# First level of the score matrix handled at the head of VectorE's order, its diagonal written by ScalarE, router matmuls joined

## The diff under test

- VectorE begins a step with the decay of level 0. It copies level 0 through its mask after the first two of the four low parts (`low_part`) of the transposed input, and no longer writes the diagonal.
- ScalarE writes the diagonal of the pair's blocks at the end of the step before, in eight activations that scale the identity.
- In the unit loop each level's decay and masked copy stand ahead of the convolution of the same index, and no longer behind it.
- The cross-block parts are computed after units 12, 13, 14 and 15, one each.
- The high and low parts of the router weights lie in one matrix, at columns 0 and 32, so that two matmuls for each half of the features take the place of three. The matrix `both` adds the two results when the logits are turned.

```diff
 NO_TOKEN = 1 << 20
+LOW = 32
...
 SCORES_AT = {2 * (l - 1): l for l in range(1, LEVELS)}
-CROSS_AT = {13: (0,), 14: (1,), 15: (2, 3)}
+CROSS_AT = {12: 0, 13: 1, 14: 2, 15: 3}
 TOT_AT = [2 * L - (2 * L >> l) for l in range(LEVELS + 1)]
...
         res = sb("res", [P, QB, DM])
-        lgt = sb("lgt", [E, 2, L])
+        lgt = sb("lgt", [LOW + E, 2, L])
         lg = sb("lg", [P, QB, E])
...
         wout_lo = sb("wout_lo", [P, CD, DM], F32R)
-        gate_hi = sb("gate_hi", [P, KD, P], F32R)
-        gate_lo = sb("gate_lo", [P, KD, P], F32R)
+        gate_two = sb("gate_two", [P, KD, P], F32R)
+        gate_hi = gate_two[:, :, 0:E]
+        gate_lo = gate_two[:, :, LOW:LOW + E]
         masks = sb("masks", [P, LEVELS * P // 2], U8)
...
         a_neg = sb("a_neg", [P, DS])
-        gb = sb("gb", [E, 1])
+        gb = sb("gb", [LOW + E, 1])
+        both = sb("both", [LOW + E, E])
...
             sp_eng.dma_start(xn[0][:, :, 0:DM], x_pair[0]).then_inc(x_loaded[0], 16)
-            small = [(ident[:, :], ident_d), (rows[:, :], rows_d), (a_neg[:, :], a_row), (gb[:, :], gate_b),
+            small = [(ident[:, :], ident_d), (rows[:, :], rows_d), (a_neg[:, :], a_row), (gb[:, :], gate_b), (both[:, :], both_d),
                      (convs[:, :, :], conv.rearrange("(c p) n -> p c n", p=P)),
...
                 for k in range(KD):
-                    for wi, xi in ((gate_hi, xt_hi), (gate_hi, xt_lo), (gate_lo, xt_hi)):
-                        ins = pe.matmul(ps[:, :], wi[:, k, :], xi[:, k, ab, :], start=(n == 0), stop=(n == 3 * KD - 1))
+                    for xi in (xt_hi, xt_lo):
+                        ins = pe.matmul(ps[:, :], gate_two[:, k, :], xi[:, k, ab, :], start=(n == 0), stop=(n == 2 * KD - 1))
                         n += 1
...
                     ins = pe.matmul(ps[:, q * E:(q + 1) * E], lgt[:, q // KB, q % KB * P:(q % KB + 1) * P],
-                                    ident[0:E, 0:E], start=True, stop=True)
+                                    both[:, :], start=True, stop=True)
                 ins.then_inc(stage_full, 1)
...
                     if do_cd and u in CROSS_AT:
-                        for part in CROSS_AT[u]:
-                            cross(n, part)
+                        cross(n, CROSS_AT[u])
                 if do_cd:
...
-            pe.wait_ge(small_loaded, 16 * 6)
+            pe.wait_ge(small_loaded, 16 * 7)
             step(Pair(0, -1), True, False)
...
+            def clear_gm(m):
+
+                act.wait_ge(wout_split, 2)
+                act.wait_ge(large_ready, 1)
+                after(act, diag_ready, m.count(1, 1))
+                after(act, yout_full, m.plus(-1).count(YOUT, 2 * CD))
+                for ab in range(2):
+                    for j in range(KB):
+                        ins = act.activation(gm[:, ab, j * L:j * L + P], ident[:, :], ACT.Copy,
+                                             scale=diag[:, 2 * j + ab:2 * j + ab + 1])
+                ins.then_inc(gm_cleared, 1)
+
             def step(n, do_ab, do_cd):
...
                     high_part(m, 2), high_part(m, 3)
-                    units(m, range(14))
-                for part, us in enumerate((range(14, 15), range(15, 16))):
+                    units(m, range(13))
+                for u in range(13, 16):
                     if do_cd:
-                        cross_copy(n, part)
+                        cross_copy(n, CROSS_AT[u - 1])
                     if do_ab:
-                        units(m, us)
-                if do_cd:
-                    cross_copy(n, 2)
+                        units(m, [u])
                 if do_ab:
...
                     for ab in range(2):
-                        staged(m, B_LOGIT + ab, lgt[:, ab, :], bank(m, B_LOGIT + ab)[0:E, :], ACT.Identity, bias=gb[:, :])
+                        staged(m, B_LOGIT + ab, lgt[:, ab, :], bank(m, B_LOGIT + ab)[0:LOW + E, :], ACT.Identity, bias=gb[:, :])
                 if do_cd:
...
                     staged(m, B_RANK, rk[:, :], bank(m, B_RANK)[:, 0:2 * E])
-
-            act.wait_ge(small_loaded, 16 * 6)
+                    clear_gm(m)
+
+            act.wait_ge(small_loaded, 16 * 7)
             act.activation(a_neg[:, :], a_neg[:, :], ACT.Exp).then_inc(a_exp, 1)
...
-            def clear_gm(n, ab):
-
-                if ab == 0:
-                    dve.wait_ge(wout_split, 2)
-                    after(dve, diag_ready, n.count(1, 1))
-                after(dve, yout_full, n.plus(-1).count(YOUT, (ab + 1) * CD))
-                for j in range(KB):
-                    ins = dve.tensor_scalar(gm[:, ab, j * L:j * L + P], ident[:, :], diag[:, 2 * j + ab:2 * j + ab + 1],
-                                            None, ALU.mult)
-                ins.then_inc(gm_cleared, 1)
-
             def mask_level(n, l):
...
                 else:
-                    after(dve, gm_cleared, n.count(2, 2))
+                    after(dve, gm_cleared, n.count(1, 1))
                 dve.wait_ge(large_ready, 1)
...
                 m, l = n.plus(1), n.plus(2)
+                if do_cd:
+                    next_decay(n, 0)
                 if do_ab:
...
                 if do_cd:
-                    clear_gm(n, 0), clear_gm(n, 1)
+                    mask_level(n, 0)
                 if do_ab:
                     low_part(m, 2), low_part(m, 3)
-                if do_cd:
-                    next_decay(n, 0)
-                    mask_level(n, 0)
                 for u in range(16):
-                    if do_cd and u - 1 in SCORES_AT:
-                        next_decay(n, SCORES_AT[u - 1])
-                        if SCORES_AT[u - 1] == LEVELS - 1:
+                    if do_cd and u in SCORES_AT:
+                        next_decay(n, SCORES_AT[u])
+                        if SCORES_AT[u] == LEVELS - 1:
                             scale_between(n)
-                        mask_level(n, SCORES_AT[u - 1])
+                        mask_level(n, SCORES_AT[u])
                     if do_ab:
...
-            dve.memset(gate_hi[:, :, :].bitcast(F32), 0.0)
-            dve.memset(gate_lo[:, :, :].bitcast(F32), 0.0).then_inc(table_step, 1)
-            dve.wait_ge(small_loaded, 16 * 6)
+            dve.memset(gate_two[:, :, :].bitcast(F32), 0.0).then_inc(table_step, 1)
+            dve.wait_ge(small_loaded, 16 * 7)
             dve.wait_ge(table_step, 1)
-            dve.tensor_copy(gate_hi[:, :, 0:E], g_stage)
+            dve.tensor_copy(gate_hi, g_stage)
             dve.tensor_copy(base[:, :], base0).then_inc(table_step, 1)
             dve.wait_ge(table_step, 2)
-            dve.tensor_tensor(gate_lo[:, :, 0:E], g_stage, gate_hi[:, :, 0:E].bitcast(F32), ALU.subtract)
+            dve.tensor_tensor(gate_lo, g_stage, gate_hi.bitcast(F32), ALU.subtract)
             dve.wait_ge(a_exp, 1)
...
         "gate_w": np.asarray(L0_ffn_gate_w),
-        "gate_b": np.asarray(L0_ffn_gate_b)[:, None],
+        "gate_b": np.concatenate([np.asarray(L0_ffn_gate_b), np.zeros(LOW, np.float32)])[:, None].astype(np.float32),
+        "both_d": np.concatenate([np.eye(E), np.zeros((LOW - E, E)), np.eye(E)]).astype(np.float32),
         "ew": np.asarray(L0_ffn_expert_w),
```

More of the change, by code:

```diff
@@ L123, in mamba_moe @@
 def mamba_moe(nc, x, w_in, w_x, w_out, conv, a_row, gate_w, gate_b, ew, eb, mask, ident_d, upper_d,
-              rows_d, out):
+              both_d, rows_d, out):
     T = x.shape[0]
```

## What the kernel has to compute

```python
xn = layernorm(x)                                   # x: 32 x 512 x 256
x_in, z = split(xn @ W_in.T)                        # 512 + 512 channels
xc = silu(causal_conv(x_in, conv_w, taps=4) + conv_b)
ssm = xc @ W_x.T                                    # B (64), C (64), dt (1)
dt = softplus(ssm[..., -1])
h_t = exp(-exp(A_log) * dt_t) * h_(t-1) + x_t * (B_t * dt_t)
y_t = h_t . C_t
mamba = ((y + xc * D) * silu(z)) @ W_out.T
logits = xn @ gate_w + gate_b                       # 8 experts
moe = expert_w[argmax(logits)] applied to xn, plus its bias
out = x + mamba + moe
```

## The kernel as it stood

| what | value |
|---|---|
| median of 3 runs | 1758.49 us |
| the profiled execution, its time / its span | 1758.01 us / 1755.8 us |
| TensorE busy | 1556.9 us (89%) |
| VectorE busy | 1175.9 us (67%) |
| ScalarE busy | 631.6 us (36%) |
| mean granted TensorE clock | 0.956 of full speed |
| one operation of the convolution, 128 x 511 (mean) | 0.749 us |
| two copies of router logits of successive pairs begin at | 600.22 and 691.46 us |

### One profiled run, no edit

One profiled execution on the slowest core, in us unless ns is written; L12 is line 12 of the kernel. 1 busy time (PEld: TensorE's weight loads), 2 busy tenths in 40 slices (PEclk: granted clock), 3 DMA queues, 4 the chain that ended last, 5 costly groups with the idle time before them and its releaser, 6 DMA issues. The chain is left out here.

```text
span 1755.8 us, 30481 instructions
## 1 busy us (share of the span) xinstructions
PE 1556.9 (89%) x9424; PEld 1242.1 (71%) x9425; DVE 1175.9 (67%) x2642; ACT 631.6 (36%) x1243; POOL 538.6 (31%) x594
## 2 busy tenths in 40 slices
PE   6798989899999999898989898989898976887776
PEld 5677677778677777777777777777777765666665
DVE  6776777676767776767676867777677664455444
ACT  4343434343424343433434343434343421122221
POOL 0304041313222131314140505040403135356555
PEclk9899999999999999999999999999999996988888
DMA  3101101020202020202020201111110106377775
GB/s 127 48 1 43 56 34 64 29 70 13 85 11 88 1 97 1 98 1 97 1 98 1 80 18 64 35 43 54 40 58 31 43 25 198 108 231 232 234 227 166
DMA packets 97329, 129.36 MB, mean 74 GB/s; under 512 B 12780, under 2 KB 83951, under 8 KB 97072
## 3 DMA queue, kind: packets, MB, share of 16 engines
q1 hardware_dynamic: 77520, 74.84, 14.1%
q0 software_dynamic: 19680, 52.79, 8.3%
HBM read 74.82 MB, written 53.81 MB: 73 GB/s over the span
## 5 line engine op out<-in xcount | busy, mean ns | idle before, releaser
L496 PE MATMUL yout<-gm,xct 128*128 128x512 f32 (+3 forms) x1024 | 286.8, 436 | 0.7 <-issue 0.7
L496 PEld LDWEIGHTS yout<-gm,xct 128*128 128x128 f32 x1024 | 179.8, 191 | 106.7 <-issue 63.2
L781 DVE SCALAR_TENSOR_TENSOR xc<-proj,convs,xc 128x511 f32<-128x511 f32 (+2 forms) x192 | 143.7, 749 | 89.2 <-ACT xc L629 84.7
L469 PEld LDWEIGHTS level<-cb 64*128 64x128 f32 x1792 | 115.5, 196 | 113.6 <-DVE gm L813 60.5
L469 PE MATMUL level<-cb 64*128 64x64 f32 x1792 | 130.8, 287 | 72.8 <-DVE gm L813 64.0
L1096 POOL TENSOR_SCALAR var_eps<-mv 128x8 f32<-128x8 f32 x16 | 3.9, 242 | 596.7 <-DVE mv L755 596.7
L512 PE MATMUL yout<-wout_hi,gy_hi 128*128 128x256 f32 x512 | 149.6, 292 | 33.6 <-DVE xc L825 15.2
L825 DVE SCALAR_TENSOR_TENSOR xc<-xc,convs,yout 128x512 f32<-128x512 f32 x128 | 95.5, 746 | 119.8 <-PE yout L496 117.0
L1176 POOL DMA_INDIRECT out_x<-xc,pos x136 | 135.9, 999 | 98.8 <-DVE pos L1082 57.0
L1121 POOL DMA_INDIRECT xs_dram<-xn,pos x128 | 127.4, 996 | 124.1 <-DVE pos L916 89.9
L781 DVE SCALAR_TENSOR_TENSOR xc<-yout,convs,xc 128x511 f32<-128x511 f32 (+2 forms) x192 | 143.0, 745 | 23.0 <-ACT xc L629 18.5
(11 more groups left out here) (168 smaller groups left out, 3300.7 us busy)
## 6 DMA issues: line engine op xcount, KB each, us to landing
xn<-xs_dram SPq DMA_DIRECT2D x136, 128.5 KB, 3.1
xc<-rs_dram SPq DMA_DIRECT2D x136, 128.0 KB, 3.1
xn<-in_x SPq DMA_DIRECT2D x16, 1024.0 KB, 8.1
res<-in_x SPq DMA_DIRECT2D x16, 1024.0 KB, 5.7
out_x<-xc,pos POOLq DMA_INDIRECT x136, 3.2
xs_dram<-xn,pos POOLq DMA_INDIRECT x128, 2.5
rs_dram<-res,pos POOLq DMA_INDIRECT x128, 2.4
xc<-in_ew SPq DMA_DIRECT2D x1, 2048.0 KB, 17.8
```

The lines of the kernel that those rows point to most:

```text
L469: ins = pe.matmul(level_bank[ab][:, j * P:j * P + P // 2], left, right, start=True, stop=True)
L496: ins = pe.matmul(ps[:, j * P:L], xct[:, j, c * P:(c + 1) * P], gm[:, ab, j * L:(j + 1) * L - j * P], start=(j == 0), stop=(j == KB - 1))
L781: ins = dve.scalar_tensor_tensor(out_c[:, s:L], unit_bank[u % 4][:, 0:L - s], convs[:, c, DC - 1 - s:DC - s], out_c[:, s:L], ALU.mult, ALU ...
```

## Measured

The kernel now needs 3.7% less time.

The changed kernel takes 1693.62 us, the median of 4 runs (1692.25 to 1698.33), against 1758.75 us for the kernel before in the 4 runs beside them: a ratio of 0.9626, 95% interval 0.9597 to 0.9655. The change saves 65 us, 3.7%.

A forecast was written before the change was run, and what follows sets the result against it. TensorE was taken to bound the steps: 2.85 + 1.7 + 0.9 = 5.45 us a step, 82 us over 15 steps, some 2 us in the last, less a few microseconds for moved waits, gave 1678 us, range 1662 to 1708.

The forecast's parts named there:

- Level 0's copy is ready before unit 0: Head of a step: level 0's masked copy needs only the first two low parts and ends before unit 0 is projected.
- All three waits go: TensorE's three waits a step for VectorE's masked copies of the levels were all to vanish, saving 2.85 us a step.
- The convolutions come later and hold nothing up: Unit loop: each convolution's bank is asked for only four units on, leaving over a microsecond to spare.
- the way to a slower kernel: Convolutions end 1.3 us later and hold up seven units a step: 137 us lost, about 1811 us; chance of slower 0.03.
- Router matmuls, 0.9 us a step: Router matmuls on TensorE go from 12 to 8 in a step, at 0.23 us each, saving 0.9 us a step.
- The clock's fall behind the first wait: After the wait before level 1's scores, TensorE's clock falls to 0.66 for 5 us; 1.7 us a step expected to vanish.
- ScalarE writes the diagonal at no cost: ScalarE was to write the diagonal while it is idle, adding no time.
- Some 2 us more in the last step: In the last step, where VectorE is alone on the path, some 2 us more were to be saved.
- the 1703 us given for a clock's fall that stays: Alternative forecast for the whole kernel: about 1703 us if the clock's fall behind the first wait stays.

## Looking back

### Why the prediction was right in its course and over in its size

The changed kernel saves 65 us (1758.75 to 1693.62 us); the forecast was 1678 us, 80 us less, with a range of 1662 to 1708 us that holds the time.

**The main cause.** In each step TensorE no longer waits for VectorE's masked copies of the levels. These waits came to 31.4 us over 1000 us before, 2.85 us a step, and to nothing after. With fewer router matmuls, 0.93 us a step, a step that the clock doesn't disturb went from 89.68 to 86.01 us, 3.67 us less. The falls of TensorE's clock to half went from 11 to 3 in 14 steps, which is worth some 13 us more. Behind the waits stands an order and no amount of work: VectorE copies level 0 ahead of the last two low parts (the low halves of the transposed input), and each further level ahead of a convolution. With the four low parts put first again, and the diagonal still on ScalarE, the wait before level 1's scores was back at 2.02 us and the kernel took 1753.4 us, so 56 to 60 us of the 65 us were lost again (the kernel before took 1762.2 us beside it). With the diagonal put back on VectorE in the new order it took 1702.3 us, and outside the last step no wait for the copies came back.

**Level 0's copy is ready before unit 0, the first unit of the projection, is done: right.** It ended 1.8 us ahead of the scores that need it.

**All three waits go: right, and it took both orders.** The forecast was 2.85 us a step, and that is what went, outside the last step. The convolution had to move too: with convolutions ahead of the levels again the kernel took 1727.5 us, since the two short waits of 0.4 us came back and a third of 1.00 us appeared before level 2. The trace of the kernel before doesn't show that third wait, as the 2.04 us before level 1 covered it. With the head's new order alone, put on the kernel before, the wait of 2.04 us went but waits of 1.00, 0.40 and 0.43 us stood in each step, and the gain was 25 us (1735.5 against 1760.3 us).

**The convolutions come later and hold nothing up: right.** From 300 to 1300 us no projection unit waits for its bank, so the way to a slower kernel, by which the convolutions would hold up seven units in a step, didn't come about. TensorE needs 4.0 us for two units and a level; VectorE has 0.5 us to spare in the same time.

**Router matmuls, 0.9 us a step: right.** With three matmuls for two again a step without a fall of the clock took 0.93 us more and the kernel 1709.4 us.

**The clock's fall behind the first wait costs 1.7 us a step and goes with it: this is the term that was mis-sized.** The forecast read one fall in one step and counted it in all 15, 26 us. In truth the same wait of 2.0 us stands in every step of the kernel before, and the granted clock fell to half behind it in 9 of 14; two more falls followed the idle time at the edge of the loop, where the forecast saw none. After the change 3 are left, so 8 went. A fall behind the wait lengthened a step by 1.54 us, not by 1.7 us. In all the clock gave back some 13 us, 12 us less than forecast.

That a wait in one piece at the head of a step lets the clock fall held in part. With the low parts first again, a wait of 2.02 us, there were 30 falls in 14 steps, 20 of them behind the wait. With a wait of 1.86 us added among the projection units there were 9, 8 of them at or behind it. With the convolutions ahead of the levels again, where the waits of 1.00, 0.4 and 0.4 us are nearly the same sum, there were 2. But the kernel before with only the head's new order has the same three short waits and had 8, none of them behind the first wait. So what stands around the waits matters too, and why the wait of 2.0 us was followed by 20 falls in one kernel and 9 in another is not settled by these runs. All counts are of one execution each, and the 30 of the slowest of its four.

The Trainium skill, TensorE: Matmul & The Clock Gate, section "What's actually happening", says that the gate passes either half or all of the pulses and that the window in which the monitor behind it looks at TensorE runs free of the kernel's start. The traces agree with the first: apart from the microseconds in which the clock changes, every one stands at 0.50 or 1.00. They fit the second in that equal waits of 2.0 us were followed by a fall in 9 steps of 14 and by none in 5, but no run here shows the monitor itself.

**ScalarE writes the diagonal at no cost: right in 14 steps, missed in the first.** The eight activations take 2.45 us in a pause of ScalarE. In the first step they wait for VectorE to split the output weights into high and low parts; ScalarE is idle for 6.7 us before them, and its copies behind them come late. TensorE waited 3.26 us for one of these copies:

```profile
70.04 2.44 ACT L673 ACTIVATE gm<-ident,diag 128x128 f32<-128x128 f32 x8 [6.74 <-DVE wout_lo L1021]
```

```profile
73.98 1.97 PE L461 MATMUL stage<-ident,xc 128*128 128x128 f32 x8 [3.26 <-ACT xct L613]
```

The first step became 0.9 us shorter and not 3.7 us: 85.23 us against 86.10 us. With the diagonal put back on VectorE in the new order it took 81.66 us. So in this one step the diagonal on ScalarE costs 3.6 us (one execution each), while in a later step it is worth 0.15 us.

**Some 2 us more in the last step: almost nothing was left of it.** VectorE reached the end of the last level chain 1.7 us sooner, but from the last router copy to the end of the span the kernel took 332.8 us, as against 333.0 us before. What took the 1.5 us back was not followed up.

So the forecast of 82 us in 15 steps stood against 64.5 us measured (63.6 us in 14 steps and 0.9 us in the first): 12 us too much for the clock, 3 us in the first step apart from the clock, 1 us at the loop's edge, and 1 us because a step without falls gained 3.67 us and not 3.75 us. The errors all lie on one side, and the time is inside the range because the range reached past the 1703 us given for a clock's fall that stays.

### What to carry to other kernels

When one engine's queue feeds two consumers, look at what stands ahead of the result that the bottleneck engine asks for first; moving work off the queue may change nothing where that work filled a pause. A long wait hides shorter ones behind it, so the parts of a reordering have to be tried together, and each one's worth depends on the others. A fall of the clock read in one step is counted over all steps before it is multiplied. Work moved to an idle engine is looked at in the first step too, where its inputs may not be ready yet.

### What the runs showed of the hardware

- The same wait of TensorE, about 2.0 us in one piece, was followed by a half clock in some steps and not in others: 9 of 14 in the kernel before. Spells at half clock came singly or two in a row. In each, 1.7 us worth of clock was lost; a step grew by 1.54 us with one behind the wait and by 0.75 us with one among the output products.
- The number of spells doesn't follow from the sum of the idle time. In a step without falls TensorE was idle for 5.1 us with the low parts first (a wait of 2.02 us at the head), for 5.0 us with the convolutions ahead of the levels (waits of 1.00, 0.4 and 0.4 us), and for 4.9 us with only the head's new order on the kernel before (the same three waits); the 14 steps had 30, 2 and 8 spells. The kernel before was idle for 5.9 us and had 11.
- The spread of the times went in part with the clock. With the low parts first the slowest of four runs took 1764.6 us at a mean granted clock of 0.939, the fastest 1746.2 us at 0.948; with the convolutions ahead of the levels the four lay between 1724.7 and 1730.0 us, at 0.965 to 0.962.
- Eight scaled copies of 128 x 128 took 2.45 us on ScalarE and 1.73 us on VectorE.
